# Layer norm of the routed experts: scale and shift on ScalarE, gamma and beta on GpSimd, in place of two VectorE passes

**Trace summary.** One profiled execution on the slowest core, in us unless ns is written; L12 is line 12 of the kernel. 1 busy time (PEld: TensorE's weight loads), 2 busy tenths in 40 slices (PEclk: granted clock), 3 DMA queues, 4 the chain that ended last, 5 costly groups with the idle time before them and its releaser, 6 DMA issues. The chain is left out here.

```text
span 710.2 us, 15783 instructions
## 1 busy us (share of the span) xinstructions
PE 628.8 (89%) x6016; PEld 509.5 (72%) x6016; DVE 446.9 (63%) x1169; ACT 323.3 (46%) x775; POOL 260.8 (37%) x273
## 2 busy tenths in 40 slices
PE   5997999999999999999999997388499999999844
PEld 2556996479998469998459886366387787777744
DVE  5279750763430564441497774588269999999853
ACT  3462235744444754443744421335268467463510
POOL 3001287301110001110354632238554456556583
PEclk9899899999999999999999999579799999999885
DMA  8300231116764016661010100330123021000021
GB/s 268 118 1 2 88 127 49 55 39 180 204 192 135 1 32 199 193 191 42 24 42 17 31 17 2 106 93 31 44 62 86 21 76 43 15 17 1 23 56 53
DMA packets 40602, 52.84 MB, mean 74 GB/s; under 512 B 5584, under 2 KB 30160, under 8 KB 40528
## 3 DMA queue, kind: packets, MB, share of 16 engines
q1 hardware_dynamic: 37456, 45.53, 21.3%
q0 software_dynamic: 3072, 6.30, 2.9%
HBM read 41.26 MB, written 10.55 MB: 73 GB/s over the span
## 5 line engine op out<-in xcount | busy, mean ns | idle before, releaser
L967 POOL TENSOR_TENSOR og_g<-o_g,gate 128x512 f32<-128x512 f32 x32 | 41.0, 1283 | 261.1 <-DVE o_g L1128 146.4
L834 ACT ACTIVATE hT<-bank,we 128x128 f32<-128x128 f32 x156 | 44.9, 385 | 77.5 <-PE bank L709 77.5
L600 PE MATMUL bank<-xT,wqkv 128*128 128x512 f32 x128 | 62.9, 615 | 0.0
L1233 DVE TENSOR_SCALAR ebuf<-ebuf 128x512 f32<-128x512 f32 x64 | 28.8, 450 | 54.1 <-ACT ebuf L894 54.0
L1143 DVE TENSOR_TENSOR obuf<-bank,we 128x128 f32<-128x128 f32 x39 | 11.2, 287 | 72.3 <-PE bank L719 72.3
L1097 DVE TENSOR_TENSOR sm<-bank,causal 128x512 f32<-128x512 f32 x64 | 41.1, 683 | 17.5 <-PE bank L618 17.5
L894 ACT ACTIVATE ebuf<-bank 128x512 f32<-128x512 f32 x64 | 38.0, 598 | 25.8 <-PE bank L600 22.2
L719 PE MATMUL bank<-we,hT 128*128 128x128 f32 x312 | 43.3, 282 | 0.0
L926 POOL DMA_INDIRECT xn<-eo_sorted,posi x32 | 31.6, 986 | 30.9 <-DMA eo_sorted<-obuf 21.9
L1776 POOL TENSOR_TENSOR xdt<-xtok,dt_all 128x512 f32<-128x512 f32 x16 | 16.7, 1043 | 67.7 <-ACT xtok L1675 67.6
L709 PE MATMUL bank<-xTr_all,we 128*128 128x128 f32 x312 | 41.2, 275 | 0.0
(11 more groups left out here) (283 smaller groups left out, 1554.3 us busy)
## 6 DMA issues: line engine op xcount, KB each, us to landing
we<-in_we SPq DMA_DIRECT2D x39, 578.0 KB, 4.0
w<-in_we SPq DMA_DIRECT2D x19, 258.0 KB, 3.1
xs_sorted<-zero_t SPq DMA_DIRECT2D x1, 2496.0 KB, 12.5
eo_sorted<-obuf SPq DMA_DIRECT2D x39, 64.0 KB, 3.8
xTr_all<-xs_sorted SPq DMA_DIRECT2D x9, 256.0 KB, 3.6
wqkv<-in_w_qkv SPq DMA_DIRECT2D x2, 768.0 KB, 8.2
x_all<-in_x SPq DMA_DIRECT2D x4, 256.0 KB, 3.8
xr<-xs_sorted SPq DMA_DIRECT2D x4, 256.0 KB, 2.9
```

Of the source, the lines that this page charges most:

```text
L600: filled0(pe.matmul(o[:, :], wqkv[:, c:c + P], xT[:, g, :], start=True, stop=True), "qk", g, j)
L834: m = act.activation(hT[:, t % 2, i, :], psum0("eh", t)[:, i * P:(i + 1) * P], ACT.Gelu, bias=bias[:, i:i + 1])
L967: pool.tensor_tensor(og_g[:, :, :], o_g[:, :, :], gate[:, :, p * P:(p + 1) * P], ALU.mult).then_inc(og_ready, 1)
```

**Starting point.**

- runs: 709.67 us median (707.07 to 710.25)
- the profiled execution: 711.96 us, span 710.2 us
- PE busy: 628.8 us (89%)
- DVE busy: 446.9 us (63%)
- ACT busy: 323.3 us (46%)
- POOL busy: 260.8 us (37%)
- chain that ended last, by line: PE bank L1546 3%; DVE gv L2060 2%; PE bank L1434 2%; POOL g_all L1759 2%; DVE Lm L1993 2%

**Reference program.**

```python
def _layer_norm(x, gamma, beta, eps=1e-12):
    mu = jnp.mean(x, axis=-1, keepdims=True)
    var = jnp.mean(jnp.square(x - mu), axis=-1, keepdims=True)
    return (x - mu) * jax.lax.rsqrt(var + eps) * gamma + beta

h = gelu(einsum('th,ehi->tei', x, W1) + b1)        # E=4, H=128, I=512
y = einsum('te,tei->ti', onehot, h) @ Wo + bo + x
g = silu(_layer_norm(y, ln_gamma, ln_beta))
x = x + s * g
```

**Modification.**

`finish` on VectorE, two `scalar_tensor_tensor` per tile, is gone. GpSimd computes `shift = 0 - mean * rstd` in two small instructions behind the root. ScalarE makes `x * rstd + shift` with one activation per tile, early in its unit, between `bc` and `squares`. GpSimd multiplies by gamma and adds beta over the whole set at the head of its unit, and ScalarE's last SiLU stands ahead of GELU instead of behind it.

```diff
--- before.py
+++ after.py
@@ -1329,6 +1329,8 @@
             part1 = s1("part1", P, 2, GT)
             ve1 = s1("ve1", P, GT)
             rstd1 = s1("rstd1", P, 2, GT)
+            shift1 = s1("shift1", P, 2, GT)
+            zero4 = s1("zero4", P, GT)
             g_all = s1("g_all", P, B, NT, D)
             fin = s1("fin", P, NT, B, D)
 
@@ -1343,6 +1345,7 @@
             (scattered1, ve1_ready, rstd1_ready, v_ready, g_ready, dve_steps1) = (sem(n) for n in (
                 "scattered1", "ve1_ready", "rstd1_ready", "v_ready", "g_ready", "dve_steps1"))
             skip_ready, xb_ready = sem("skip_ready"), sem("xb_ready")
+            root1_ready, yh_ready, scaled_ready = sem("root1_ready"), sem("yh_ready"), sem("scaled_ready")
             w1_loaded = [sem(f"w1_loaded{z}") for z in range(WS1)]
             rows_back = [sem(f"rows_back{z}") for z in range(NU - GATHER_AT)]
             xr_loaded = [sem(f"xr_loaded{z}") for z in range(2)]
@@ -1703,6 +1706,16 @@
                                                bias=w1[:, j % WS1, 512 + i:512 + i + 1])
                         taken1(m, "eh", j)
 
+                    def unit_variance(q):
+                        z = q % 2
+                        act.wait_ge(rstd1_ready, q + 1)
+                        if q >= 2:
+                            act.wait_ge(g_stored[z], 16 * (q // 2))
+                        for k in range(set_size(q)):
+                            m = act.activation(gv[:, z, k, :], xb[:, z, k, :], ACT.Identity, scale=rstd1[:, z, k:k + 1],
+                                               bias=shift1[:, z, k:k + 1])
+                        m.then_inc(yh_ready, 1)
+
                     def last_silu(q):
                         n = set_size(q)
                         act.wait_ge(v_ready, q + 1)
@@ -1711,6 +1724,8 @@
                     def step(u):
                         if u + 1 < NU:
                             bc(u + 1)
+                        for q in fin_at(u):
+                            unit_variance(q)
                         if u:
                             squares(u - 1)
                         if u + 1 < NU:
@@ -1724,13 +1739,13 @@
                             put_roots(n)
                         if u + 1 < NU:
                             tokens(u + 1)
+                        for q in fin_at(u):
+                            last_silu(q)
                         for q in eh_at(u):
                             if q:
                                 full1(act, "ef", q - 1)
                             for k in range(set_size(q)):
                                 gelu(GT * q + k)
-                        for q in fin_at(u):
-                            last_silu(q)
 
                     bc(0)
                     z_silu(0)
@@ -1817,11 +1832,26 @@
                     def set_root(q):
 
                         pool.wait_ge(ve1_ready, q + 1)
-                        pool.tensor_tensor(rstd1[:, q % 2, :], ve1[:, :], minus_half[:, 0:GT], ALU.pow).then_inc(rstd1_ready, 1)
+                        z = q % 2
+                        pool.tensor_tensor(rstd1[:, z, :], ve1[:, :], minus_half[:, 0:GT], ALU.pow).then_inc(root1_ready, 1)
+                        pool.wait_ge(root1_ready, 2 * q + 1)
+                        pool.tensor_tensor(shift1[:, z, :], mean1[:, z, :], rstd1[:, z, :], ALU.mult).then_inc(root1_ready, 1)
+                        pool.wait_ge(root1_ready, 2 * q + 2)
+                        pool.tensor_tensor(shift1[:, z, :], zero4[:, :], shift1[:, z, :], ALU.subtract).then_inc(rstd1_ready, 1)
+
+                    def affine(q):
+
+                        n, z = set_size(q), q % 2
+                        rows = lambda t: t[:, :].unsqueeze(1).broadcast_to([P, n, D])
+                        pool.wait_ge(yh_ready, q + 1)
+                        pool.tensor_tensor(gv[:, z, 0:n, :], gv[:, z, 0:n, :], rows(gamma_b), ALU.mult).then_inc(scaled_ready, 1)
+                        pool.wait_ge(scaled_ready, q + 1)
+                        pool.tensor_tensor(gv[:, z, 0:n, :], gv[:, z, 0:n, :], rows(beta_b), ALU.add).then_inc(v_ready, 1)
 
                     for h in range(MH):
                         m = pool.tensor_copy(ident4[:, h, :], ident[:, :])
                     m.then_inc(ident4_ready, 1)
+                    pool.memset(zero4[:, :], 0.0)
                     pool.memset(eps_b[:, :], 1e-5).then_inc(eps_ready, 1)
                     pool.wait_ge(taps_loaded, 32)
                     for d in range(2):
@@ -1840,6 +1870,8 @@
                     done1(pool, "sums")
                     pool.wait_ge(eps_ready, 1)
                     for u in range(NU):
+                        for q in fin_at(u):
+                            affine(q)
                         if u + 1 < NU:
                             if 0 < UNITS[u + 1][1] < NT - 1:
                                 decay(u + 1)
@@ -2034,6 +2066,8 @@
 
                     def residual(q):
                         n = set_size(q)
+                        if q >= 2:
+                            dve.wait_ge(yh_ready, q - 1)
                         dve.wait_ge(xr_loaded[q % 2], 16 * (q // 2 + 1))
                         dve.tensor_tensor(xb[:, q % 2, 0:n, :], xr[:, q % 2, 0:n, :],
                                           bo_b[:, :].unsqueeze(1).broadcast_to([P, n, D]), ALU.add).then_inc(xb_ready, 1)
@@ -2050,20 +2084,6 @@
                         then(m)
                         mean_and_variance(dve, stats1[:, 0:n, :], mean1[:, z, 0:n], part1[:, :, 0:n], ve1[:, 0:n], 1e-12, then
                                           ).then_inc(ve1_ready, 1)
-
-                    def finish(q):
-                        n, z = set_size(q), q % 2
-                        dve.wait_ge(rstd1_ready, q + 1)
-                        if q >= 2:
-                            dve.wait_ge(g_stored[z], 16 * (q // 2))
-                        for k in range(n):
-                            made = step(dve.scalar_tensor_tensor(out=gv[:, z, k, :], in0=xb[:, z, k, :], scalar=mean1[:, z, k:k + 1],
-                                                                 in1=gamma_b[:, :], op0=ALU.subtract, op1=ALU.mult))
-                        after(made)
-                        for k in range(n):
-                            m = dve.scalar_tensor_tensor(out=gv[:, z, k, :], in0=gv[:, z, k, :], scalar=rstd1[:, z, k:k + 1],
-                                                         in1=beta_b[:, :], op0=ALU.mult, op1=ALU.add)
-                        m.then_inc(v_ready, 1)
 
                     def combined(t):
 
@@ -2118,8 +2138,6 @@
                             weights(u + 1)
                         for q in ef_at(u):
                             collect(q)
-                        for q in fin_at(u):
-                            finish(q)
                         for t in out_at(u):
                             combined(t)
                         for t in gathers_at(u - 1):
```

**After the run.** Change in run time: -1.1%.

The changed kernel took 701.24 us (median of 7 runs, 700.51 to 705.14) beside 709.67 us for the kernel before (7 runs, 707.0 to 711.5): a ratio of 0.9885 with a 95% interval of 0.9864 to 0.9906, or 8.2 us less (6.7 to 9.7 us by the interval); the two medians differ by 8.4 us. The forecast was 4.5 us less, so nearly twice as much came.

The account below looks back on a forecast made before the run. The prediction took TensorE and VectorE as nearly full, with TensorE's idle time bounding the gain. From 709.7 us it took 1 us for the four GELU units and 3.5 for unit 12: 705.2 us, range 701.5 to 710.0.

Parts of the forecast that it names:

- the two places of the gain: The four units with a GELU, about 1 us gained in all, and unit 12, about 3.5 us.
- What bounds the stretch: From 570 to 590 us: VectorE's freed time is worth at most TensorE's idle time, 0.78 us in 20.
- About 1 us from units 4 to 10: Four units with a GELU: between 0.5 us lost and 0.6 us gained each, about 1 us gained in all.
- `xs` 1.4 us later: GELU units: four new ScalarE activations, about 1.1 us, start near 562.5, so the `xs` of 564.15 comes about 1.4 us later.
- The next unit's `xs` about where it was: GELU units: the last SiLU has left the unit's end, so the next unit's `xs` hardly moves.
- 3.5 us from unit 12: Unit 12, without GELU: the convolution starts about 3.5 us sooner, and about 3.5 us of it reaches the end.
- GpSimd holding up `xdt`: Condition for a slower kernel: GpSimd's added work delays `xdt`, so that unit 12 gives nothing back.
- the rival: Slower kernel: `xs` delays TensorE 1.4 us in five units, unit 12 gives nothing; about 715 us; slower by over 0.5%: 0.12.

**Why the prediction was right, and which terms were off.**

The main cause of the measured 8.2 us is that VectorE's two passes are gone from its in-order list, where they stood ahead of the next unit's convolution, outputs and scan. TensorE needs the banks that these empty. In the units behind the first four norms it waited 2.8 us for them before the change (1.7 for the convolution, 0.9 for the scan, 0.2 for the outputs) and not at all after it, and behind unit 12 another 2.21 us for the convolution. Another 2.1 us for the scan, in the units of the norm itself, went too, but 1.7 us of such waits stay in a kernel that makes no norm, so the passes are not their cause. In return TensorE's waits for `xs`, the activation that ScalarE makes from the convolution, grew from 0.4 to 3.9 us. These sums of waits do not give the 8.2 us by themselves; the runs do. With the passes put back beside the new norm, into a tile that nobody reads, the kernel took 712.64 us in place of 701.24; with the norm taken off VectorE and made nowhere it took 701.91 us.

The forecast was 4.5 us less and 8.2 came, on the very end of the range. The direction and the two places of the gain were right; that the number still fell at the range's end owes something to luck, since both shares were set too low.

- **What bounds the stretch: right that both engines were nearly full, wrong as a bound.** The prediction said that VectorE's freed time is worth at most what TensorE stands idle, 0.78 us in 20. The four pairs of units that hold a GELU and a norm took 104.39 us in place of 108.47, which is 0.75 us in 20, but that the two numbers agree is luck. TensorE was idle for 5.85 us in these pairs before and still for 3.90 after, so the idle time gave 1.95 us; 2.1 us more came because its matmuls took less busy time, 100.49 in place of 102.62 us, without the waits in front of them. With unit 12 the gain was 8.6 us, where the idle time before was 8.3 us in all and 4.3 of it fell away.
- **About 1 us from units 4 to 10: the step that failed, as a size.** It was 4.1 us by the trace. The prediction let the delay that ScalarE's added work puts on `xs` take back most of what VectorE frees. Comparing the kernel without any norm with the one that has the new norm and the SiLU at its old place, the added work on ScalarE and GpSimd cost about 1 us in the four pairs, and the move of the SiLU ahead of GELU gave 1.5 us, more than that work cost. Without any norm the pairs took 104.92 us, 3.55 us less than before. With the passes put back in these units alone the kernel took 708.96 us.
- **`xs` 1.4 us later: too much, from two terms that were off in opposite ways.** The four activations took 1.65 us, not 1.1: each has a pointer for its scale and one for its bias and takes 477 ns, while GELU's, with one pointer, take some 385 ns in the first layer's rows. They also follow each other every 0.39 us, where the forecast had taken GELU's pace of 0.265 us in this layer; no run shows why GELU's is closer. The Trainium skill, page "ScalarE: Activation LUTs", section "What ACT_TABLE_LOAD costs", gives 186 ns + 0.833 ns per element, 93 ns more for each pointer operand, and 93 ns of overlap between neighbours; for 128 elements and two pointers that is 479 ns, an estimate from the page, and the trace agrees with 477. But in unit 6 the root came sooner: counted from the second product of the unit ahead it began at 6.80 us in place of 7.34, since a step of the statistics ahead of it on VectorE took 0.52 us in place of 1.06. `xs` began at 11.38 in place of 10.61 us. So `xs` came 0.8 us later, TensorE waited 0.50 us for it, and its wait of 0.63 us for the scan's bank, just behind it, was gone, which paid for that.
- **The next unit's `xs` about where it was: wrong, it came 0.8 us sooner.** Counted from the same product this `xs` began at 24.97 us before and 24.20 after. Of this 0.54 us is the last SiLU, which no longer stands between GELU's end and the next unit's activations (575.06 to 575.60 before), and 0.26 us is GELU's earlier start. The SiLU's wait for VectorE is not in it: in unit 6 the table load ended just when the passes did, and in all four units ScalarE waited for them once, for 1.0 us.
- **3.5 us from unit 12: right in mechanism, somewhat low.** The trace gives 4.5 us; putting the passes back in unit 12 alone costs 3.8 us by the ratios and 3.9 us in the trace. The convolution, forecast 3.5 us sooner, began 4.4 us sooner (21.19 us behind the last second product before, 16.82 after). The 6.96 us wait of ScalarE and the 2.21 us wait of TensorE are both gone, but it was TensorE's that cost the time: with the passes put back in unit 12 alone ScalarE's SiLU did not wait for them, TensorE waited 2.21 us for the convolution all the same, and 3.9 of the 4.5 us were lost. Before the change `xs` waited another 0.83 us for the convolution after ScalarE's long wait, so the convolution was the later of the two. Part of the trace's 4.5 us is TensorE's clock: from 656 to 664 us, with TensorE idle for 2.5 of the 8 us, the kernel before was granted 0.70 of full speed, a mixture of the levels of 1.2 and 2.4 GHz, and unit 13's output product of sixteen matmuls took 3.09 us in place of 2.05. In the kernel with the passes put back, where TensorE was idle for 3.1 of 8 us in the same stretch, the clock was granted in full and the product took 2.02 us; so the passes alone do not bring the fall about, and what sets it is left open. The execution in the trace before took 711.96 us, above the median of 709.67, so a part of this may be its own.
- **GpSimd holding up `xdt`, the rival's condition: it did not.** After the change GpSimd still waited 32.0 us for `xtok` ahead of `xdt` (the products that it makes from ScalarE's tokens), and in unit 6 it was GpSimd that waited, for 0.19 us. The rival's own sum was off: 1.4 us in each of five units is 7 us, which makes 716.7 us and not about 715.

Moving the passes to the head of the unit, with all of them still on VectorE, gave 715.63 us although they fell from 25.5 to 10.8 us in all: TensorE then waited 7.3 us for the outputs that stood behind them. So neither less busy time on VectorE nor the SiLU's earlier place explains the gain; what does is that nothing of the norm stands ahead of steps that TensorE waits for. At their old place the passes were also slowed by GpSimd beside them, and no run took that slowdown away with the place kept, so how much of the 8.2 us it holds is not shown.

**What to carry to other kernels.**

Where two engines run in-order lists and are both nearly full, price a move over the whole stretch by the waits of the engine that stays full (here TensorE's), all of them and not only the largest. Its idle time is a first size and no bound, since a wait can also lengthen the work behind it: here 8.3 us of idle time stood against a gain of 8.6. And don't let the receiving engine's new work cancel it before its own waits ahead of that engine are counted: here it cost about 1 us in the four pairs, and a better place for one of ScalarE's steps gave more than that back. Ask what stands behind the moved work in its list: the same passes cost more in half the time when the outputs stood behind them. And where one late step stops two engines, ask which of them the end hangs on: here the wait of 6.96 us was worth less than 1 us, and the convolution that TensorE waited 2.21 us for nearly all of it.

**What the runs showed of the hardware.**

An instruction of VectorE's first pass, 128x128 with two SBUF tensors as inputs, took 1.05 us in the mean while GpSimd ran its own instructions one behind the other, and 0.345 us at the head of the unit, where GpSimd was idle. VectorE's `Mm`, which reads PSUM and one SBUF tensor, took between 0.66 and 0.69 us in either kernel, beside GpSimd too. The Trainium skill, page "SBUF — State Buffer", section "Who interferes with whom", says that a VectorE instruction with two SBUF inputs contends with a GpSimd instruction that reads SBUF, and its section "Summary: rules for kernel authors" that the second one to issue is blocked until the first has finished. The trace agrees: in unit 6 the first two instructions of the pass ended at 570.84 and 572.18 us, each 0.1 to 0.2 us behind the end of a GpSimd instruction. The change brought one such case of its own, the sum of the residual and the bias in unit 6, which took 1.32 us and 0.66 before: GpSimd's `xdt` (564.65 to 565.69) now ran beside that sum, where before the change it had ended 0.3 us ahead of it.

A wait can cost TensorE more than its idle time: the first expert product of 32 matmuls took 4.03 us behind a wait of 0.39 or 0.63 us and 3.84 us without one, at full clock in both kernels. Not every group shows it: the second expert product took 3.84 us behind a wait of 0.40 us and without one.
